# Three weight buffers and two mean buffers for staged matrices, up's comparisons beside three plain pairs

### What is the reference?

```python
def _binary_diff_weight(w, base):
    d = w - base
    coeff = jnp.mean(jnp.abs(d))
    return base + coeff * jnp.sign(d)

# x: (32, 32, 512), one 32x32 matrix per batch row chosen by itok
y = jnp.einsum('bct,bcd->bdt', x, weights[condition])
W1 = _binary_diff_weight(w1, mean_w1)      # gate, 1792 x 512
W3 = _binary_diff_weight(w3, mean_w3)      # up,   1792 x 512
W2 = _binary_diff_weight(w2, mean_w2)      # down, 512 x 1792
gate = jnp.einsum('bsh,ih->bsi', y, W1)
up = jnp.einsum('bsh,ih->bsi', y, W3)
h = jax.nn.silu(gate) * up
out = x + jnp.einsum('bsi,hi->bsh', h, W2)
```

### What does the change do?

Staged weights get three buffers and staged means two of their own, with semaphores of their own (before, two buffer pairs). The ring keeps three reload slots instead of four. Pair 3 becomes a plain pair. All seven comparisons of up's weights stand in the orders of VectorE and ScalarE ahead of the loop over steps, the first of them ahead of gate's coefficient; down's seven stand in steps 5 to 11, one each. The matmul that sums the means goes from the end of steps 5 and 12 into steps 6 and 13, into another bank, and `full` of the next matrix's first pair follows it.

```diff
...
     PAIR = 2 * UNIT
     QUAD = UNIT // 2
     PAIRS = TILES // 2
-    SETS_OF_STAGE = 2
-    RELOADS = 4
+    RELOADS = 3
     FIRST_RELOAD = PAIRS - RELOADS
     H_SLOTS = 4
     WARM_UP = 26
...
-    CLASSIC = [1, 2]
+    CLASSIC = [1, 2, 3]
     SEVEN = [q for q in range(1, 2 * PAIRS) if q not in CLASSIC]
...
     BLOCKS = 14
-    ABSORBED = ({4: 4, 5: 6, 6: 7, 7: 8, 8: 10, 9: 11, 10: 12, 11: 13}, {4: 5, 7: 9})
+    ABSORBED = ({5: 7, 6: 8, 7: 9, 8: 10, 9: 11, 10: 12, 11: 13}, {})
     W1_CHUNKS = [(u * UNIT, PAIR) for u in range(0, TILES - 2, 2)] + [
         ((TILES - 2) * UNIT, UNIT),
...
         comb = quarter[3]
-        stage = [(ring[:, 0:PAIR], ring[:, PAIR:2 * PAIR]), (quarter[1], ring[:, 2 * PAIR:3 * PAIR])]
+        stage_w = [quarter[1], ring[:, 2 * PAIR:3 * PAIR], ring[:, 3 * PAIR:4 * PAIR]]
+        stage_m = [ring[:, 0:PAIR], ring[:, PAIR:2 * PAIR]]
         psum = ctx.enter_context(nc.psum_tensor("psum", [P, 8, 512], F32))
         MEAN_BANK = 7
...
         AB_BANKS = [0, 2, 4]
         C_BANKS = [6, 7]
-        OUT_BANKS = [4, 5, 7, 0, 1, 6, 2, 3]
+        LAST = [AB_BANKS[(len(SEVEN) - 1 - i) % 3] for i in range(3)]
+        LAST_C = [C_BANKS[(len(SEVEN) - 1 - i) % 2] for i in range(2)]
+        OUT_BANKS = [LAST[2], LAST[2] + 1, LAST_C[1], LAST[1], LAST[1] + 1, LAST_C[0], LAST[0], LAST[0] + 1]
         itok_in = sem("itok_in")
         choices_in = sem("choices_in")
         diag_zeroed = sem("diag_zeroed")
         x_loaded = [sem(f"x_loaded{i}") for i in range(2)]
         w1_in = [sem(f"w1_in{c}") for c in range(CHUNKS)]
-        stream_in = [sem(f"stream_in{i}") for i in range(2)]
+        staged_w = [sem(f"staged_w{i}") for i in range(3)]
+        staged_m = [sem(f"staged_m{i}") for i in range(2)]
         reload_in = [sem(f"reload_in{i}") for i in range(RELOADS)]
         residual_in = sem("residual_in")
         out_done = sem("out_done")
...
                 w, m = (w3_flat, m3_flat) if r < PAIRS else (w2_flat, m2_flat)
                 pair = slice(r % PAIRS * PAIR, (r % PAIRS + 1) * PAIR)
                 if r == 0:
+                    sp.wait_ge(t_added, 1)
+                elif r == 1:
+                    sp.wait_ge(plain_low_ready, 1)
+                elif r == 2:
+                    sp.wait_ge(plain_low_ready, 2)
+                else:
+                    sp.wait_ge(sign_done, r - 2)
+                    sp.wait_ge(abs_done, r - 2)
+                sp.dma_start(stage_w[r % 3], w[:, pair]).then_inc(staged_w[r % 3], 16)
+                if r == 0:
                     sp.wait_ge(early_low_ready, 2)
+                elif r == 1:
                     sp.wait_ge(first_low_ready, 3)
-                elif r == 1:
-                    sp.wait_ge(t_added, 1)
-                    sp.wait_ge(plain_low_ready, 1)
-                else:
-                    sp.wait_ge(sign_done, r - 1)
-                    sp.wait_ge(abs_done, r - 1)
-                sp.dma_start(stage[r % 2][0], w[:, pair]).then_inc(stream_in[r % 2], 16)
-                sp.dma_start(stage[r % 2][1], m[:, pair]).then_inc(stream_in[r % 2], 16)
+                else:
+                    sp.wait_ge(diff_ready, r - 1)
+                sp.dma_start(stage_m[r % 2], m[:, pair]).then_inc(staged_m[r % 2], 16)
             def reload(q):
...
                     sp.wait_ge(sums_ready, 3 * (nth(before) + 1))
                 sp.dma_start(slot(q), m[:, pair]).then_inc(reload_in[i % RELOADS], 16)
-            for r in range(5):
+            for r in range(PAIRS):
                 staged(r)
-            reload(PAIRS)
-            for i in range(5, 2 * PAIRS):
-                staged(i)
-                reload(i + 3)
-            for q in range(2 * PAIRS + 3, 3 * PAIRS):
+            for i in range(PAIRS):
+                reload(PAIRS + i)
+                staged(PAIRS + i)
+            for q in range(2 * PAIRS, 3 * PAIRS):
                 reload(q)
             sp.wait_ge(abs_done, 2 * PAIRS)
             sp.wait_ge(up_drained, PAIRS)
...
                     bank = psum[:, MEAN_BANK, 0:parts]
                 else:
                     pe.wait_ge(abs_done, phase * PAIRS)
-                    last = phase * PAIRS - 1
-                    pe.wait_ge(c12_ready, nth(last) - 1)
-                    bank = bank_c(last)[:, 0:parts]
+                    i = len(SEVEN) if phase == down else nth(phase * PAIRS)
+                    if i - 3 < GATE_SEVEN:
+                        pe.wait_ge(gate_drained, i - 2)
+                    else:
+                        pe.wait_ge(up_drained, i - 2 - GATE_SEVEN)
+                    bank = psum[:, AB_BANKS[i % 3], 0:parts]
                 nc.tensor.matmul(bank, mean_of[:], abs_sum[:, phase, 0:parts], start=True, stop=True)\
                   .then_inc(mean_summed, 1)
...
                                                     stop=(k == KT - 1))
                         last.then_inc(classic_summed, 1)
-            def second_pair(group):
+            def classic(q, group):
                 t, half = group // 2, group % 2
                 if group == 0:
-                    pe.wait_ge(plain_low_ready, 1)
+                    pe.wait_ge(plain_low_ready, q - 1)
                 if half == 0:
-                    pe.wait_ge(classic_drained, 1 + t)
-                whole(psum[:, STEP_BANKS[t] + half, :], 0, t * UNIT, half).then_inc(classic_summed, 1)
+                    pe.wait_ge(classic_drained, 2 * CLASSIC.index(q) - 1 + t)
+                whole(psum[:, STEP_BANKS[t] + half, :], q % 2, t * UNIT, half).then_inc(classic_summed, 1)
             def product(dst, high, low, part, b, start):
...
                     pe.wait_ge(gate_drained, i - 2)
                 else:
                     pe.wait_ge(up_drained, i - 2 - GATE_SEVEN)
+                if q == PAIRS:
+                    pe.wait_ge(coeff_ready, 2)
                 of_plain(bank_a(q), q, A11, B11, True).then_inc(p1_summed, 1)
             def p5(q):
...
                     pe.wait_ge(coeff_ready, 1)
                 else:
                     pe.wait_ge(c12_ready, i - 1)
-                    if q in (PAIRS - 1, 2 * PAIRS - 1):
-                        pe.wait_ge(coeff_ready, q // PAIRS + 2)
                 of_sums(bank_c(q), q, S1, T1, True).then_inc(p5_summed, 1)
             def p6(q):
...
             def first_step(q):
                 p1(q)
-                second_pair(1)
+                classic(q - 1, 1)
                 p5(q)
-                second_pair(2)
+                classic(q - 1, 2)
+                classic(q - 1, 3)
                 p6(q)
-                second_pair(3)
                 p3(q)
             def step(q):
                 p1(q)
                 p7(q - 1)
+                if q in (PAIRS - 1, 2 * PAIRS - 1):
+                    mean(q // PAIRS + 1, PAIRS)
                 p5(q)
                 p2(q - 1)
                 p6(q)
                 p4(q - 1)
-                if q in (PAIRS - 2, 2 * PAIRS - 2):
-                    mean(q // PAIRS + 1, PAIRS)
                 p3(q)
             def add_tile(u, g, start, stop):
...
             early_base(1)
             early_sign(1)
             first_pair()
-            second_pair(0)
+            for group in range(4):
+                classic(2, group)
+            classic(3, 0)
             first_step(SEVEN[0])
             for q in SEVEN[1:]:
                 step(q)
...
             def signs(r):
                 act.wait_ge(diff_ready, r + 1)
-                nc.scalar.activation(sign_of(PAIRS + r), stage[r % 2][0], ACT.Sign, saturate=False)\
+                nc.scalar.activation(sign_of(PAIRS + r), stage_w[r % 3], ACT.Sign, saturate=False)\
                   .then_inc(sign_done, 1)
             def abs_of_diff(r):
-                nc.scalar.activation(stage[r % 2][0], stage[r % 2][0], ACT.Abs,
+                nc.scalar.activation(stage_w[r % 3], stage_w[r % 3], ACT.Abs,
                                      accum_out=abs_sum[:, 1 + r // PAIRS, r % PAIRS:r % PAIRS + 1])\
                   .then_inc(abs_done, 1)
...
                 act.wait_ge(full_ready, q - 1)
                 if q == 2 or q == SEVEN[0]:
                     act.wait_ge(early_sign_summed, 4)
+                elif q in CLASSIC:
+                    act.wait_ge(classic_summed, 4 * CLASSIC.index(q) - 4)
                 elif q in SEVEN:
                     if nth(q) >= 3:
                         act.wait_ge(p4_summed, nth(q) - 2)
...
             w1_signs(1)
+            signs(0)
             act.wait_ge(first_full_ready, 1)
             nc.scalar.copy(w_high[:, 1, 0:QUAD], slot(1)[:, 0:QUAD]).then_inc(first_high_ready, 1)
             act.wait_ge(first_full_ready, 2)
...
             nc.scalar.copy(w_high[:, 1, UNIT:PAIR], slot(1)[:, UNIT:PAIR]).then_inc(first_high_ready, 1)
             w1_signs(2)
             early_silu(0)
+            plain_high(2)
+            abs_of_diff(0)
             t_high(0, T1)
-            plain_high(2)
+            classic_silu(1, 0)
             w1_signs(3)
```

(113 more changed lines are left out.)

### What did one profiled run look like?

How to read it: one execution, slowest core, us unless ns; L and a number is a source line. 1 busy time by engine, 2 the same in 40 slices (tenths; PEclk the granted TensorE clock), 3 DMA queues, 4 the chain that set the end, 5 groups by cost and what they waited for, 6 DMA issues and landing times. The chain is left out here.

```text
span 261.0 us, 2908 instructions
## 1 busy us (share of the span) xinstructions
PE 242.9 (93%) x1096; PEld 200.3 (77%) x1096; DVE 177.3 (68%) x214; ACT 135.3 (52%) x188; POOL 1.2 (0%) x5
## 2 busy tenths in 40 slices
PE   8999999996499779997999899999999999999995
PEld 8988888884378568885878678888888888888883
DVE  4899689977756838785998989986784516343053
ACT  5399879597589537594653745372141333313000
POOL 1000000000000000000000000000000000000000
PEclk9999999999589979999999999999999999999999
DMA  6999207144935651533615512220027400000035
GB/s 191 409 409 402 79 10 241 75 164 158 352 133 185 252 207 54 190 102 139 241 21 224 178 65 80 80 82 1 0 83 214 187 0 0 3 0 0 0 111 213
DMA packets 12190, 36.11 MB, mean 138 GB/s; under 512 B 1296, under 2 KB 1808, under 8 KB 12176
## 3 DMA queue, kind: packets, MB, share of 16 engines
q1 hardware_dynamic: 12176, 35.92, 38.6%
HBM read 33.82 MB, written 2.10 MB: 138 GB/s over the span
## 5 line engine op out<-in xcount | busy, mean ns | idle before, releaser
L531 PE MATMUL psum<-w_high,y_high 128*128 128x512 f32 x112 | 43.6, 389 | 0.0
L532 PE MATMUL psum<-w_low,y_high 128*128 128x512 f32 x112 | 43.6, 389 | 0.0
L533 PE MATMUL psum<-w_high,y_low 128*128 128x512 f32 x112 | 43.6, 389 | 0.0
L437 PE MATMUL psum<-y_high,plain_w_high 128*128 128x512 f32 x66 | 27.3, 414 | 10.5 <-ACT hidden L689 6.2
L437 PE MATMUL psum<-y_high,w_high 128*128 128x512 f32 x88 | 35.0, 398 | 0.0
L441 PE MATMUL psum<-y_high,w_low 128*128 128x512 f32 x88 | 35.0, 397 | 0.0
L439 PE MATMUL psum<-y_low,w_high 128*128 128x512 f32 x88 | 34.9, 396 | 0.0
L1009 DVE TENSOR_TENSOR y_low<-hidden,y_high 128x1024 fp32r<-128x1024 f32 x14 | 17.0, 1223 | 25.5 <-ACT y_high L725 25.3
L725 ACT CAST y_high<-hidden 128x1024 fp32r<-128x1024 f32 x14 | 14.7, 1054 | 36.2 <-PE psum L533 35.0
L441 PE MATMUL psum<-y_high,plain_w_low 128*128 128x512 f32 x66 | 26.4, 401 | 0.0
L439 PE MATMUL psum<-y_low,plain_w_high 128*128 128x512 f32 x66 | 26.4, 401 | 0.0
(11 more groups left out here) (99 smaller groups left out, 406.0 us busy)
## 6 DMA issues: line engine op xcount, KB each, us to landing
ring<-in_m SPq DMA_DIRECT2D x34, 512.0 KB, 4.9
ring<-in_w SPq DMA_DIRECT2D x7, 512.0 KB, 3.7
scratch<-in_w SPq DMA_DIRECT2D x7, 512.0 KB, 4.2
hidden<-in_w SPq DMA_DIRECT2D x6, 512.0 KB, 13.2
hidden<-in_x SPq DMA_DIRECT2D x2, 1024.0 KB, 7.1
scratch<-in_x SPq DMA_DIRECT2D x1, 2048.0 KB, 10.1
out<-scratch SPq DMA_DIRECT2D x8, 256.0 KB, 2.2
hidden<-in_cond_w SPq DMA_DIRECT2D x1, 256.0 KB, 2.7
```

The source lines that it names most:

```text
L437: nc.tensor.matmul(dst, high[:, n], y_high[:, b + k, :], start=start and k == 0, stop=False, skip_group_check=True)
L531: nc.tensor.matmul(dst, h_high, w_high[:, w_set, m], start=start, stop=False)
L532: nc.tensor.matmul(dst, h_high, w_low[:, w_set, m], start=False, stop=False)
L533: return nc.tensor.matmul(dst, h_low, w_high[:, w_set, m], start=False, stop=stop)
```

### How fast was the old version?

| | |
|---|---|
| median of three runs | 264.21 us (263.45 to 264.26) |
| the profiled execution's own time | 262.76 us |
| its span in the profile | 261.0 us |
| TensorE busy | 242.9 us (93%), 1096 matmuls |
| VectorE busy | 177.3 us (68%) |
| ScalarE busy | 135.3 us (52%) |
| granted TensorE clock, mean | 0.980 |

### What did the forecast say?

The prediction took TensorE, busy for 93%, to bound the span. Its terms, -4.2 - 2.0 + 1.3 - 1.0 = -5.9 us, led from 264.2 to 258.3 us, range 255.0 to 262.0.

### Did it help?

Faster: a run takes 3.8% less time than it did.

| | before | after |
|---|---|---|
| median of four executions | 263.87 us (263.45 to 264.26) | 253.92 us (253.43 to 254.35) |
| ratio | | 0.9623 (0.9593 to 0.9652) |
| profiled execution: time, span | 262.76, 261.0 us | 253.43, 251.7 us |
| matmuls, TensorE busy | 1096, 242.9 us (93%) | 1102, 240.6 us (96%) |
| VectorE busy | 177.3 us | 173.9 us |

The account below looks back on a forecast made before the run.

Parts of the forecast that it names:

- The c22 waits: TensorE's four waits on VectorE's c22 sums, 3.5 us: earlier loads into three buffers should spare about 1 us.
- The means' matmul: Matmul summing up's means: its 2.7 us wait and 1.5 us of slow clock come back, 4.2 us.
- The first wait: TensorE's 6.2 us before p1 of pair 4, for ScalarE: about 4.2 stay, slow clock too; 2 us back.
- The third plain pair: On TensorE, a plain pair has 48 matmuls where seven products have 42: 1.3 us more.
- The way to the other side: absorb(0), signs(0) late, holding the first plain pair; classic_silu(3, 1) some 5 us later: 265.5 us; slower given 0.10.

### Why the time fell by more than was forecast

The kernel went from 263.87 to 253.92 us. The forecast was 258.3 (255.0 to 262.0), built from four terms. Three came out within half a microsecond; the fourth, the c22 waits, was too small by 3.6 us, and that is the miss. Measured sizes below are time between the starts of neighbouring matmuls beyond the undisturbed 0.227 us, read from the two traces.

**The c22 waits: forecast -1.0, measured -4.6. Main cause of the miss.** TensorE waited four times in the steps of up, at 124, 134, 144 and 154 us, for VectorE's c22 sum, which stands in VectorE's order behind a comparison (`absorb`). The forecast put the saving at 1 us, as what "earlier loads into three buffers" should spare, without working the figure out from a row; it did not lay out why the waits repeat. Three of the four, 2.6 us of the 4.6, came from the place of the staged loads in the DMA queue, behind a reload. The one at 124 us, 2.0 us of it, stayed with that order changed and probably came from a step with two comparisons, which no run shows by itself. The profile's own row for the four waits, 3.5 us, stood in the forecast; taken off in full it would have given 255.8 us, inside the range.

In the kernel before, each wait started with VectorE idle ahead of a comparison whose means were under way. One round of it, DMA issues and then VectorE (start us, duration, idle time ahead in brackets):

```profile
124.87 0.33 SPq L314 DMA_DIRECT2D ring<-in_m  x1
125.29 0.38 SPq L302 DMA_DIRECT2D scratch<-in_w  x1
125.72 0.42 SPq L303 DMA_DIRECT2D ring<-in_m  x1
...
130.90 1.23 DVE L907 TENSOR_TENSOR scratch<-scratch,ring 128x1024 f32<-128x1024 f32 x1 [0.87 <-DMA ring<-in_m]
...
133.56 0.68 DVE L983 TENSOR_TENSOR scratch<-psum,scratch 128x512 f32<-128x512 f32 x1
134.16 0.95 DVE L961 TENSOR_TENSOR plain_w_low<-ring,plain_w_high 128x768 fp32r<-128x768 f32 x1
...
135.14 0.33 SPq L314 DMA_DIRECT2D ring<-in_m  x1
```

The reload at 124.87 waits for the low part of the pair whose slot it overwrites, and the two loads for comparison 11 wait behind it in the queue though their buffer had been free since 117.6. They can be used 5.2 us after the last of them is issued. Comparison (130.90), sums, c22 (133.56) and the next low part (134.16) follow one another on VectorE, that low part lets the next reload go at 135.14, and the circle closes. It takes 10.3 us (124.87 to 135.14), where TensorE needs 42 x 0.227 = 9.5 us for its step: a chain slower than TensorE, whose excess is paid in every step. In the kernel after, the same loads stand one step ahead:

```profile
117.02 0.33 SPq L324 DMA_DIRECT2D ring<-in_m  x1
117.44 0.38 SPq L306 DMA_DIRECT2D scratch<-in_w  x1
117.88 0.42 SPq L313 DMA_DIRECT2D ring<-in_m  x1
...
122.31 1.22 DVE L937 TENSOR_TENSOR ring<-ring 128x1024 f32<-128x1024 f32 x1
...
131.83 1.22 DVE L937 TENSOR_TENSOR scratch<-scratch,ring 128x1024 f32<-128x1024 f32 x1
```

The load at 117.44 is the one used at 131.83, 14 us later, and the comparisons are 9.5 us apart. Four runs bear on the cause. In the kernel before, moving the staged loads ahead of the reload alone took three of the four waits away and 3.1 us off (260.57 against 263.66). In the kernel after, putting one more reload in front of them brought three waits back and cost 4.8 us (258.68). Letting the same loads go just as late, but ahead of that reload, cost nothing (253.87): VectorE used them 4.85 us after their issue without a wait. So the late start alone did not make the waits; they came when the reload's own issue and its 512 KB stood in front as well. Restricting the kernel after to two staged weight buffers brought none of the waits back. Three buffers were the wrong reason here.

The wait at 124 us has another source. The kernel before makes two comparisons in step 7, and the load of comparison 10 starts at 115.69, when ScalarE is done with comparison 8 in its buffer; VectorE waits 3.14 us for it:

```profile
115.69 0.33 SPq L302 DMA_DIRECT2D ring<-in_w  x1
116.07 0.43 SPq L303 DMA_DIRECT2D ring<-in_m  x1
...
120.62 1.23 DVE L907 TENSOR_TENSOR ring<-ring 128x1024 f32<-128x1024 f32 x1 [3.14 <-DMA ring<-in_m]
```

It stayed when only the queue's order was changed, and was not there in the kernel after with two weight buffers, which makes one comparison a step. That leaves the spreading of the comparisons over the steps as its likely cure; no run did that alone, so this is not shown.

The Trainium skill, Perfetto Trace Analysis, section Optimization Strategy, says that the same gap repeated on the engine that should be full can mean too little memory for the next tile's buffers. The waits at 124, 134, 144 and 154 us look just like that; three of the four went without any more memory, so here the measurement points to the queue.

**The means' matmul: forecast -4.2, measured -4.6.** This matmul sums up's means from the absolute values that ScalarE has formed. In the kernel before it stood at the end of step 5 and waited 2.7 us for the seventh of them. The wait and the half-clock matmuls behind it went as forecast. But the forecast gave as its reason that all of up's comparisons run ahead of step 5 and that the matmul stands in step 6. The second is enough: in the kernel before, with the matmul behind p7 of the next step (6 for up's means, 13 for down's), its bank and VectorE's order there changed to match and no comparison moved to another step, the wait was gone and the time 4.1 us lower (259.57 against 263.66).

**The first wait: forecast -2.0, measured -1.9.** TensorE runs dry until ScalarE has emptied the last plain pair's second bank pair. The forecast counted twenty-one ScalarE operations from 58.8 us and set the end of the last one, `classic_silu(3, 1)`, at 77.6 and TensorE running dry at 73.4. In the trace of the kernel after:

```profile
77.56 1.01 ACT L703 ACTIVATE hidden<-psum 128x1024 f32<-128x1024 f32 x1
...
78.72 0.47 PE L449 MATMUL psum<-y_high,plain_w_high 128*128 128x512 f32 x1 [4.72 <-ACT hidden L703]
```

The operation ends at 78.57, and TensorE is dry from 74.0 on. The count of one in-order queue by durations from the rows was good to 1 us in 19. That the term itself came out so close is in part luck: the wait shrank by 1.5 us and not by 2.0, and the half-clock matmuls behind it, forecast to stay, cost 0.4 us less, a share that changes from one execution to the next (below). This is also where the third buffer counts: with two, the wait was 8.1 us instead of 4.7, and the time 2.6 us higher.

**The third plain pair: forecast +1.3, measured +1.4** (six matmuls of 0.227 us). Comparisons of up now run beside it; what that gave is not shown, as no run took it out alone. The kernel before with queue and matmul reordered took 258.15 us; the rest of the change, with three buffers, comparisons beside the plain pairs and the third plain pair, is worth 4.2 us net of those matmuls.

**The way to the other side** was that the first comparison and its sign, now ahead of gate's coefficient, come late from their load. The comparison ran at 31.85 and the coefficient at 33.55, as before (33.54), so that cost nothing.

### What carries over to other kernels?

Look for waits that repeat once a step and lay out one round from queue to queue: if the round is longer than the busiest engine's step (here 10.3 us against 9.5), its excess is paid in every step, and a cut inside it that opens the circle gives it back. In this queue a load that stood behind another issue's semaphore wait was as late as that wait; check what stands in front of a late load, and how much it moves, before giving it another buffer. And a reduction that the busiest engine only performs, but does not use at once, can stand behind the next products that need nothing from it.

### What did the runs show of the hardware?

Three loads of 512 KB issued back to back could be used 5.2 to 6.5 us after the last one was issued (125.72 to 130.90 us in the kernel before; 119.09 to 124.61 and 129.70 to 136.15 us in the kernel after with a reload in front); two of them alone were in time for use 4.85 us after the last issue.

The granted clock was 0.50, the 1.2 GHz level, in 70.0:72.5 of the kernel before, behind the 6.24 us wait, and in 80:82 of the kernel after, behind the 4.72 us wait; matmuls then start 0.43 us apart instead of 0.227. It was 0.50 also in 94:96 of the kernel before, behind the wait of 2.7 us before the means' matmul; waits of 2.3 us and less on c22 were followed by no such stretch. The Trainium skill, TensorE: Matmul & The Clock Gate, section "Wait — 56ns, not 53.3ns?", states 426.7 ns for 512 columns at the cold clock, and the traces agree (0.42 to 0.43 us); for the warm clock it states 215.7 ns, and here it is 227 ns, which decides for this kernel.

How long the clock stays low isn't set by the length of the wait alone: behind the same 6.24 us wait 8 matmuls were 0.43 us apart in one trace and 12 in another, 0.8 us of difference from no change in the code ahead of it. The executions of one kernel differ in their clock too: two of the four of the kernel after had a mean clock of 0.993 and took 253.43 and 253.56 us, the other two had 0.986 and took 254.27 and 254.35 us.
